# A transformer block on eight cores: output projection read from eight PSUM banks, bias as a matmul of two rows, mean removed beside the chain, token mix later

## The chip, the cores and the metric
The kernel runs on all 8 cores of one Trainium2 chip. Each core computes 4 of the 32 sequences and no core talks to another. The metric is device time in microseconds of the slowest core.

## What is computed
x is 32 sequences of 2048 tokens with 1024 features, float32. The layer norms have no gain or bias.
```python
x = x + LN(attention(LN(x)))      # 16 heads of 64; key j for query i if i-512 <= j <= i
x = x + LN(ffn(LN(x)))
# attention: q, k, v = h @ W.T + b; rotary embedding over all 1024 features of q and k (half-split)
#            softmax(q k / 8) @ v, then @ Wo.T + bo
# ffn: prev = the token before (zeros for the first)
#      xr = mu_r*h + (1-mu_r)*prev;  xk = mu_k*h + (1-mu_k)*prev
#      sigmoid(xr @ Wr.T) * (square(relu(xk @ Wk.T)) @ Wv.T)
```

## The kernel before
A core walks through 16 blocks of 512 tokens (NSEQ*NB iterations of the loop over it). An iteration has four stages on TensorE: values of the block (v_group, 8 groups of 8 matmuls), queries and keys with rotation (rope_pair, 16 groups), attention of 8 pairs of heads into which the 24 matmul groups of the FFN of the block before are woven (scores, attend, ffn_group), and the output projection of four tiles of 128 tokens (wo_tile, 8 groups). The text calls these stages values, rotation, attention and projection, and cuts an iteration at the start of a projection, so that its values and rotation belong to the next block.

Nothing is scheduled by hardware: Sched keeps a list of instructions per engine, and each engine works through its list in order. Order (class at the top, variable od) sets that order: matmul code advances a nominal time (od.step), and od.at(t, f) puts follow-up work into the engines' lists at nominal time t. Slots (variable free) hands out buffers: take returns the token of the last user, on which the next one waits. All plain and transposing DMAs go through SP's queue, in order too. The seven weight matrices go through a ring of three 2 MB buffers; a load is put into SP's list where the code frees the buffer.

After the projection each tile goes through o_chain (before: line 585). The projected tile is evicted with the bias to oa (L572). s1 normalizes it on ScalarE (L591), adds the residual tokens xs on GpSimd into ys (L593), and stores ys to DRAM (yst) for the end of the FFN. s2 and s3 normalize ys into ht (L607), s4 transposes ht into axh. There are two buffers each of oa, xs, ys and ht, so tile 2 uses those of tile 0 and tile 3 those of tile 1. When all four tiles are transposed, mix forms per 128 features the token difference dx on GpSimd (L632) and xr and xk on VectorE (L636), while rope_pair rotates: two products per matmul group on VectorE (L372) into rsc, sums on GpSimd (L379), which free rsc. Statistics are L290 to L292 on VectorE, the reciprocal root two instructions on GpSimd (L293, L294), and the factor nm = -mean*rstd is L298 on VectorE. The ln1_tile function normalizes the tokens of the next block during attention. fold_bias runs in iteration 0 only.

PSUM has eight banks of 512 float32 columns: sA and sB (two banks each; rotation and scores), av0, av1 (attend) and pj0, pj1 (every other group).

## Time and profile before
| | us |
|---|---|
| three runs | 3160.61, 3161.99, 3252.86 |
| median | 3161.99 |
| profiled execution | 3162.49 |
| its span on the slowest core (core 0) | 3159.6 |
| spans of the other cores | 3126.3 to 3157.8 |
| TensorE matmuls busy | 2183.5 (69%) |
| VectorE busy | 1605.2 (51%) |
| ScalarE busy | 965.5 (31%) |
| GpSimd busy | 975.1 (31%) |

All rows are of core 0, in microseconds from the start of its span. A share of busy time is a mean over stages with different limits, so the stages are read one by one, and for each the wait that ends last. A wait for several things is put down to the one that came last.

### The profile page before, as it was taken

What the parts mean: (1) busy time and instruction counts of PE and PEld (TensorE: products, weight loads), DVE (VectorE), ACT (ScalarE), POOL (GpSimd) and SP (SyncE); (2) the same over time, 40 slices, a digit from 0 to 9 for tenths busy, and PEclk for the clock granted to TensorE, in tenths of its full rate; (3) what the DMA queues carried; (4) which work ended last, traced back from release to release, by engine and by line L of the source; (5) the groups of instructions that cost most, each with busy time, mean ns of one, the idle gap of its engine ahead of it and who ended that gap; (6) DMA issues with size and microseconds to landing.
All of it is one profiled execution on the core that took longest, in us unless ns stands there. A gap on an engine that the chain in (4) does not pass through costs nothing.

```text
span 3159.6 us, 40297 instructions; the slowest of 8 cores (3126.3 to 3159.6 us)
## 1 busy us (share of the span) xinstructions
PE 2183.5 (69%) x13222; PEld 943.3 (30%) x13456; DVE 1605.2 (51%) x2952; ACT 965.5 (31%) x1121; POOL 975.1 (31%) x1051
## 2 busy tenths in 40 slices
PE   0064686767877677787867678686877768687765
PEld 0022232332323233232323233242333324233322
DVE  0044555455654546555554556555555555545454
ACT  0012251432414133241612224161532225152331
POOL 0031414233241423324142332514233241414332
PEclk9996898898988889898988989898988889898987
DMA  9944365563646646354654636465564645556352
GB/s 107 162 120 121 120 181 188 144 198 125 181 134 182 190 138 204 132 175 144 186 183 142 213 124 189 130 189 182 147 207 133 194 136 171 173 165 203 111 191 71
DMA packets 287212, 504.48 MB, mean 160 GB/s; under 512 B 214624, under 2 KB 214752, under 8 KB 272224
## 3 DMA queue, kind: packets, MB, share of 16 engines
q1 hardware_dynamic: 286448, 487.22, 50.4%
q0 software_dynamic: 560, 14.68, 4.2%
q8 instruction: 111, 1.82, 0.2%
q14 instruction: 93, 0.76, 0.1%
HBM read 399.07 MB, written 81.79 MB: 152 GB/s over the span
## 4 chain that ended last, share of the span: by engine, by line
PE 24%; DMA 23%; DVE 15%; POOL 15%; issue 9%; another core or an unknown queue 5%; SPq 4%; ACT 3%; DVEq 0%; POOLq 0%; ACTq 0%
DMA xs<-x 15%; PE pj L278 14%; DVE rsc L372 5%; DMA axh<-ht 5%; POOL ys L593 4%; PE av L463 3%; POOL qT L379 3%; DVE xk L636 3%; DMA ys<-yst 3%; PE sB L278 2%; POOL dx L632 2%; POOL ys L549 2%; SPq L180 2%; PE sA L278 2%
## 5 line engine op out<-in xcount | busy, mean ns | idle before, releaser
L426 ACT ACTIVATE P<-sA,neg 128x1024 bf16<-128x1024 f32 (+2 forms) x304 | 310.7, 1022 | 813.3 <-PE sA L419 813.2
L278 PE MATMUL pj<-ring,xr 128*128 128x512 bf16 x1940 | 513.6, 410 | 51.3 <-DVE xr L636 35.5
L278 PE MATMUL pj<-ring,hfm 128*128 128x512 bf16 x1006 | 288.7, 448 | 331.8 <-DMA hfm<-ht 177.5
L293 POOL TENSOR_SCALAR mv<-mv 128x1 f32<-128x1 f32 x256 | 58.0, 226 | 1305.2 <-DVE mv L292 993.1
L278 PE MATMUL pj<-ring,axh 128*128 128x512 bf16 x1002 | 265.4, 420 | 144.9 <-DVE oa L572 110.9
L426 ACT ACTIVATE P<-sB,neg 128x1024 bf16<-128x1024 f32 (+1 forms) x304 | 324.7, 1068 | 98.1 <-PE sB L419 97.8
L278 PE MATMUL sB<-hfm,ring 128*128 128x512 bf16 x1008 | 270.7, 426 | 117.3 <-DVE rsc L372 115.7
L463 PE MATMUL av<-vx,P 128*128 128x65 bf16 x4480 | 194.6, 200 | 179.7 <-DVE P L446 179.7
L278 PEld LDWEIGHTS pj<-ring,xr 128*128 128x128 bf16 x2048 | 193.1, 103 | 305.4 <-issue 142.2
L278 PE MATMUL sA<-hfm,ring 128*128 128x512 bf16 x1001 | 241.6, 393 | 32.5 <-DVE rsc L372 31.3
L278 PEld LDWEIGHTS pj<-ring,hfm 128*128 128x128 bf16 x1024 | 109.8, 111 | 510.2 <-issue 437.8
L278 PE MATMUL pj<-xk,ring 128*128 128x512 bf16 x978 | 240.1, 386 | 5.4 <-issue 4.3
L463 PEld LDWEIGHTS av<-vx,P 128*128 128x128 bf16 x4480 | 167.2, 102 | 242.7 <-issue 234.3
L636 DVE SCALAR_TENSOR_TENSOR xr<-dx,murs,axh 128x512 bf16<-128x512 bf16 x128 | 116.6, 911 | 236.6 <-POOL dx L632 236.6
L591 ACT ACTIVATE oa<-oa,nm,rs 128x1024 f32<-128x1024 f32 x64 | 79.2, 1237 | 487.6 <-DVE nm L298 487.6
L379 POOL TENSOR_TENSOR qT<-rsc 128x512 bf16<-128x512 f32 x128 | 159.3, 1264 | 175.2 <-DVE rsc L372 175.2
L379 POOL TENSOR_TENSOR kT<-rsc 128x512 bf16<-128x512 f32 x128 | 159.3, 1266 | 148.7 <-DVE rsc L372 148.7
L593 POOL TENSOR_TENSOR ys<-oa,xs 128x1024 f32<-128x1024 f32 x64 | 150.1, 2346 | 173.3 <-ACT oa L591 81.5
L549 POOL TENSOR_TENSOR ys<-oa,ys 128x1024 f32<-128x1024 f32 x64 | 150.1, 2345 | 163.3 <-DMA ys<-yst 124.8
L278 PEld LDWEIGHTS pj<-ring,axh 128*128 128x128 bf16 x1024 | 104.8, 106 | 305.3 <-issue 226.6
L632 POOL TENSOR_TENSOR dx<-axh 128x512 bf16<-128x512 bf16 x128 | 145.2, 1145 | 148.8 <-DMA axh<-ht 113.2
L278 PEld LDWEIGHTS sB<-hfm,ring 128*128 128x128 bf16 x1024 | 107.2, 107 | 276.7 <-issue 189.3
(53 smaller groups left out, 2579.0 us busy)
## 6 DMA issues: line engine op xcount, KB each, us to landing
ring<-wv_bf SPq DMA_DIRECT2D x32, 2048.0 KB, 13.0
ring<-wk_bf SPq DMA_DIRECT2D x32, 2048.0 KB, 9.8
xs<-x SPq DMA_DIRECT2D x128, 512.0 KB, 5.4
ring<-wq_bf SPq DMA_DIRECT2D x16, 2048.0 KB, 10.6
ring<-wo_bf SPq DMA_DIRECT2D x16, 2048.0 KB, 9.4
yst<-ys SPq DMA_DIRECT2D x64, 512.0 KB, 4.4
ring<-wr_bf SPq DMA_DIRECT2D x16, 2048.0 KB, 7.9
ys<-yst SPq DMA_DIRECT2D x64, 512.0 KB, 5.8
```

Of the source, the lines that this page charges most:

```text
L180: return sch.op("sync", lambda e: e.dma_start(out=o, in_=i), waits, stream, 16)
L278: tok = mm(lambda e, a=a, b=b, i=i: e.matmul(dst, a, b, start=(i == 0), stop=(i == n - 1)), ws, tok=(i == n - 1))
L293: t3 = pool(lambda e: e.tensor_scalar(mv[k][:, 1:2], mv[k][:, 1:2], eps, None, ALU.add), [t2])
L372: t = dve(lambda e, slot=slot, tab=tabs[q2], src=src, bcol=bcol: e.scalar_tensor_tensor(rsc[:, BS * slot:BS * (slot + 1)], src, bcol, tab[ ...
L379: lambda e, q2=q2, op=op, md=md, dst=dst: e.tensor_tensor(dst[:, BS * md:BS * (md + 1)], rsc[:, BS * 2 * q2:BS * (2 * q2 + 1)], rsc[:, BS ...
L426: t = act(lambda e: e.activation(out=view(buf, BS * s + lo, [[2560, 2], [1, BS - lo]]), in_=view(bankt, lo, [[BS, 2], [1, BS - lo]]), func ...
L463: tm = mm(lambda e, qt=qt, sl=sl, vs=vs, c=c, i=i, last=last: e.matmul(av[hd][:, 65 * qt:65 * (qt + 1)], buf[:, 2560 * hd + BS * sl + 128 ...
L549: tz = pool(lambda e: e.tensor_tensor(ys[sl][:, :], oa[sl][:, :], ys[sl][:, :], ALU.add), [tn, ty])
L591: t6 = act(lambda e: e.activation(out=oa[sl][:, :], in_=oa[sl][:, :], func=AF.Identity, scale=rs[k][:, :], bias=nm[k][:, :]), [t5])
L593: t7 = pool(lambda e: e.tensor_tensor(ys[sl][:, :], oa[sl][:, :], xs[sl][:, :], ALU.add), [t6, tx_res[tj], free.take("y%d" % sl), y_read[sl]])
L632: t1 = pool(lambda e: e.tensor_tensor(dx[sl][:, :], axh[:, PITCH * c + 16:PITCH * c + 528], axh[:, PITCH * c + 15:PITCH * c + 527], ALU.su ...
L636: tk[c] = dve(lambda e, dst=dst, mu=mu: e.scalar_tensor_tensor(dst[:, BS * c:BS * (c + 1)], dx[sl][:, :], mu[:, c:c + 1], axh[:, PITCH * c ...
```

## The change
- The eight banks get names; wo_tile puts its eight groups into eight different banks, v_group too, and rope_pair takes the halves of sA and sB one by one.
- Each projection group begins with a matmul of two ones-rows with the bias as two bfloat16 rows (high part and rest); the eviction L572 goes, and statistics are taken from PSUM.
- o_chain: VectorE forms ys = bank*rstd + xs straight from PSUM, without the mean. The second normalization, which takes any mean off, reads that ys (u6); then another activation adds -mean*rstd in place (u7), and only that result is stored to DRAM.
- mix uses x + (mu-1)*dx, reading from column 16 of a block where it read from column 15. It begins 7.0 us (before 4.0) of nominal time after the last transposes, one feature block every 2.5 (before 2.0).
- ln1_tile takes its statistics and its normalization 1.0 us of nominal time later each.
- fold_bias prepares the two bias rows. In before the bias was a broadcast of 128 rows, loaded at the start.

```diff
+    for i in range(2):
+        for k in range(2):
+            BANK["s%d%d" % (i, k)] = sS[i][:, BS * k:BS * (k + 1)]
+        BANK["av%d" % i] = av[i][:, :]
+        BANK["pj%d" % i] = pj[i][:, :]
+    ALL_BANKS = ["s00", "s01", "s10", "s11", "av0", "av1", "pj0", "pj1"]
...
-    def ln_stats(src, src_tok, eps):
+    def ln_stats(halves, toks, eps):
 
         k = smn[0] % NSM
         smn[0] += 1
-        t = list(src_tok)
-        dve(lambda e: e.bn_stats(stt[k][:, 0:6], src[:, 0:BS]), t)
-        t1 = dve(lambda e: e.bn_stats(stt[k][:, 6:12], src[:, BS:D]))
+        for i in range(2):
+            t1 = dve(lambda e, i=i: e.bn_stats(stt[k][:, 6 * i:6 * (i + 1)], halves[i]), [toks[i]])
...
-            od.at(od.now + 2.0, norm)
-        od.at(od.now + 4.0, stats)
+            od.at(od.now + 3.0, norm)
+        od.at(od.now + 5.0, stats)
...
     def wo_tile(it, tj):
-        sl = tj % 2
         w, wt = cur["wo"]
         if tj < 2:
             tx_res[tj] = load_x(it, tj)
-        t = None
+        banks = ALL_BANKS[2 * tj:2 * tj + 2]
+        toks = []
         for hh in range(2):
             od.run()
-            bk = bank()
-            tm = group(pj[bk][:, :],
-                       [(axh[:, PITCH * md + 16 + 128 * tj:PITCH * md + 16 + 128 * (tj + 1)],
-                         w[:, D * md + BS * hh:D * md + BS * (hh + 1)]) for md in PAIRS],
-                       [free.take("pj%d" % bk), wt], [ax_tok[md] for md in PAIRS])
+            dst = BANK[banks[hh]]
+            mm(lambda e, dst=dst, hh=hh: e.matmul(dst, ones2[:, :], bohl[:, BS * hh:BS * (hh + 1)],
+                                                  start=True, stop=False),
+               [free.take(banks[hh]), t_bob[0], t_one2])
+            for i, md in enumerate(PAIRS):
+                tm = mm(lambda e, dst=dst, hh=hh, md=md, i=i: e.matmul(
+                    dst, axh[:, PITCH * md + 16 + 128 * tj:PITCH * md + 16 + 128 * (tj + 1)],
+                    w[:, D * md + BS * hh:D * md + BS * (hh + 1)], start=False, stop=(i == 7)),
+                    [wt, ax_tok[md]], tok=(i == 7))
             od.step(GROUP)
-            if hh == 0:
-                oa_t[0] = free.take("oa%d" % sl)
-            t = dve(lambda e, bk=bk, hh=hh: e.tensor_tensor(
-                oa[sl][:, BS * hh:BS * (hh + 1)], pj[bk][:, :], bob[:, BS * hh:BS * (hh + 1)], ALU.add),
-                [tm, oa_t[0], t_bob[0]])
-            free.give("pj%d" % bk, t)
+            toks.append(tm)
         wo_done[0] = tm if tj == 3 else None
-        od.at(od.now + 0.8, lambda: o_chain(it, tj, t))
+        od.at(od.now + 0.2, lambda: o_chain(it, tj, banks, toks))
...
-    def o_chain(it, tj, t):
+    def o_chain(it, tj, banks, toks):
         sl = tj % 2
-        k, t2, t4 = ln_stats(oa[sl], [t], EPS)
+        k, t2, t4 = ln_stats([BANK[banks[0]], BANK[banks[1]]], toks, EPS)
 
         def s1():
             t5 = neg_mean_rstd(k, t2, t4)
-            t6 = act(lambda e: e.activation(out=oa[sl][:, :], in_=oa[sl][:, :], func=AF.Identity,
-                                            scale=rs[k][:, :], bias=nm[k][:, :]), [t5])
-            t7 = pool(lambda e: e.tensor_tensor(ys[sl][:, :], oa[sl][:, :], xs[sl][:, :], ALU.add),
-                      [t6, tx_res[tj], free.take("y%d" % sl), y_read[sl]])
-            free.give("oa%d" % sl, t7)
+            ty = free.take("y%d" % sl)
+            for hh in range(2):
+                t7 = dve(lambda e, hh=hh: e.scalar_tensor_tensor(
+                    ys[sl][:, BS * hh:BS * (hh + 1)], BANK[banks[hh]], rs[k][:, :],
+                    xs[sl][:, BS * hh:BS * (hh + 1)], ALU.mult, ALU.add), [tx_res[tj], ty, t4])
+                free.give(banks[hh], t7)
             free.give("x%d" % sl, t7)
             if tj < 2:
                 tx_res[tj + 2] = load_x(it, tj + 2)
-            r0 = 128 * tj
-            yst_tok[(it, tj)] = dma("y%d" % sl, yst[it % 2, r0:r0 + 128, :], ys[sl][:, :], [t7])
+            k2, u2, u4 = ln_stats([ys[sl][:, 0:BS], ys[sl][:, BS:D]], [t7, t7], EPS)
 
             def s2():
-                k2, u2, u4 = ln_stats(ys[sl], [t7], EPS)
-
-                def s3():
-                    u5 = neg_mean_rstd(k2, u2, u4)
-                    u6 = act(lambda e: e.activation(out=ht[sl][:, :], in_=ys[sl][:, :], func=AF.Identity,
-                                                    scale=rs[k2][:, :], bias=nm[k2][:, :]), [u5, free.take("ht%d" % sl)])
-                    y_read[sl] = u6
-                    free.give("y%d" % sl, yst_tok[(it, tj)])
-                    od.at(od.now, s4)
-
-                def s4():
-                    if wo_done[0] is None:
-                        od.at(od.now + 0.5, s4)
-                        return
-                    o = view(axh, 16 + 128 * tj, [[PITCH, 8], [1, 128]])
-                    h2_tok[tj] = dmat("h%d" % sl, o, ht[sl][:, :], [y_read[sl], wo_done[0], col_done[0]])
-                    free.give("ht%d" % sl, h2_tok[tj])
-                    if tj == 3:
-                        ax_ok.clear()
-                        for c in range(8):
-                            od.at(od.now + 4.0 + 2.0 * c, lambda c=c: mix(it, c))
-                od.at(od.now + 2.0, s3)
-            od.at(od.now + 4.0, s2)
-        od.at(od.now + 2.0, s1)
-
-    y_read = [None, None]
+                u5 = neg_mean_rstd(k2, u2, u4)
+                u6 = act(lambda e: e.activation(out=ht[sl][:, :], in_=ys[sl][:, :], func=AF.Identity,
+                                                scale=rs[k2][:, :], bias=nm[k2][:, :]),
+                         [u5, free.take("ht%d" % sl)])
+
+                u7 = act(lambda e: e.activation(out=ys[sl][:, :], in_=ys[sl][:, :], func=AF.Identity,
+                                                bias=nm[k][:, :]), [t5])
+                r0 = 128 * tj
+                yst_tok[(it, tj)] = dma("y%d" % sl, yst[it % 2, r0:r0 + 128, :], ys[sl][:, :], [u7])
+                free.give("y%d" % sl, yst_tok[(it, tj)])
+                od.at(od.now, lambda: s3(u6))
+            od.at(od.now + 4.2, s2)
+
+        def s3(u6):
+            if wo_done[0] is None:
+                od.at(od.now + 0.5, lambda: s3(u6))
+                return
+            o = view(axh, 16 + 128 * tj, [[PITCH, 8], [1, 128]])
+            h2_tok[tj] = dmat("h%d" % sl, o, ht[sl][:, :], [u6, wo_done[0], col_done[0]])
+            free.give("ht%d" % sl, h2_tok[tj])
+            if tj == 3:
+                ax_ok.clear()
+                for c in range(8):
+                    od.at(od.now + 7.0 + 2.5 * c, lambda c=c: mix(it, c))
+        od.at(od.now + 3.0, s1)
 
     def mix(it, c):
         sl = c % 2
         t1 = pool(lambda e: e.tensor_tensor(dx[sl][:, :], axh[:, PITCH * c + 16:PITCH * c + 528],
                                             axh[:, PITCH * c + 15:PITCH * c + 527], ALU.subtract),
                   h2_tok + [free.take("dx%d" % sl), col_done[0]])
-        for dst, mu, tk in ((xr, mus[0], xr_tok), (xk, mus[1], xk_tok)):
+        for dst, mu, tk in ((xr, mum[0], xr_tok), (xk, mum[1], xk_tok)):
             tk[c] = dve(lambda e, dst=dst, mu=mu: e.scalar_tensor_tensor(
                 dst[:, BS * c:BS * (c + 1)], dx[sl][:, :], mu[:, c:c + 1],
-                axh[:, PITCH * c + 15:PITCH * c + 527], ALU.mult, ALU.add), [t1])
+                axh[:, PITCH * c + 16:PITCH * c + 528], ALU.mult, ALU.add), [t1, t_mum])
...
     def fold_bias():
         w, wt = cur["wo"]
+        t_bo = dma("bo", rsc[0:1, 0:D], bo_d[:, :], [free.take("rsc0"), free.take("rsc1")])
         for hh in range(2):
             bk = bank()
             tm = group(pj[bk][:, :],
                        [(view(bvb, md, [[0, 128]]), w[:, D * md + BS * hh:D * md + BS * (hh + 1)]) for md in range(8)],
                        [free.take("pj%d" % bk), wt, t_bvb])
-            t_bob[0] = dve(lambda e, bk=bk, hh=hh: e.tensor_tensor(
-                bob[:, BS * hh:BS * (hh + 1)], pj[bk][:, :], bob[:, BS * hh:BS * (hh + 1)], ALU.add), [tm, t_const])
-            free.give("pj%d" % bk, t_bob[0])
+            row = rsc[0:1, BS * hh:BS * (hh + 1)]
+            t1 = dve(lambda e, bk=bk, row=row: e.tensor_tensor(row, pj[bk][0:1, :], row, ALU.add), [tm, t_bo])
+            free.give("pj%d" % bk, t1)
+            t2 = dve(lambda e, hh=hh, row=row: e.tensor_copy(bohl[0:1, BS * hh:BS * (hh + 1)], row), [t1])
+            lo = rsc[0:1, BS * (2 + hh):BS * (3 + hh)]
+            t3 = dve(lambda e, hh=hh, row=row, lo=lo: e.tensor_tensor(
+                lo, row, bohl[0:1, BS * hh:BS * (hh + 1)], ALU.subtract), [t2])
+            t4 = dve(lambda e, hh=hh, lo=lo: e.tensor_copy(rel[hh][0:1, :], lo), [t3])
+            free.give("rsc%d" % hh, t4)
+            t_bob[0] = dma("bo", bohl[1:2, BS * hh:BS * (hh + 1)], rel[hh][0:1, :], [t4])
```

VectorE's list between the projection and the rotation, tiles 1 and 2 (mv, rs, nm and stt are small statistics tiles; cT, cV, cG, cS are the counters of TensorE, VectorE, GpSimd and ScalarE; x0, y0 and so on those of DMAs into and out of xs0 and ys0). Before:
```order
L298 TENSOR_SCALAR nm1<-mv1,rs1 128x1 [waits cV,cG]
L290 BN_STATS stt2<-ys0 128x6
L291 BN_STATS stt2<-ys0 128x6
L292 BN_AGGR mv2<-stt2 128x2 [waits cV]
L572 TENSOR_TENSOR oa0<-pj1,bob 128x512 [waits cT]
L290 BN_STATS stt3<-oa0 128x6 [waits cV]
L291 BN_STATS stt3<-oa0 128x6
L292 BN_AGGR mv3<-stt3 128x2 [waits cV]
```
and now:
```order
L308 TENSOR_SCALAR nm1<-mv1,rs1 128x1
L301 BN_STATS stt4<-av0 128x6 [waits cT]
L301 BN_STATS stt4<-av1 128x6 [waits cT]
L302 BN_AGGR mv4<-stt4 128x2 [waits cV]
L308 TENSOR_SCALAR nm4<-mv4,rs4 128x1 [waits cV,cG]
L602 SCALAR_TENSOR_TENSOR ys0<-av0,rs4,xs0 128x512 [waits x0,y0]
L602 SCALAR_TENSOR_TENSOR ys0<-av1,rs4,xs0 128x512
L301 BN_STATS stt5<-ys0 128x6 [waits cV]
L301 BN_STATS stt5<-ys0 128x6
L302 BN_AGGR mv5<-stt5 128x2 [waits cV]
L308 TENSOR_SCALAR nm3<-mv3,rs3 128x1
```
The factor of tile 1's second normalization (nm3) now stands behind tile 2's add into ys0, which waits on y0, the store of tile 0.

SP's list over the same four tiles (ring2<-wk_bf is the load of the key weights). Before:
```order
L180 DMA xs0<-x 128x1024 [waits cG]
L180 DMA yst<-ys0 128x1024
L180 DMA xs1<-x 128x1024 [waits cG]
L180 DMA yst<-ys1 128x1024
L180 DMA yst<-ys0 128x1024 [waits cG]
L180 DMA ring2<-wk_bf 128x8192 [waits cT]
L183 DMA_TRANSPOSE axh<-ht0 128x8x128 [waits cS]
L183 DMA_TRANSPOSE axh<-ht1 128x8x128 [waits cS]
L180 DMA yst<-ys1 128x1024 [waits cG]
L183 DMA_TRANSPOSE axh<-ht0 128x8x128 [waits cS]
L183 DMA_TRANSPOSE axh<-ht1 128x8x128 [waits cS]
```
and now:
```order
L189 DMA xs0<-x 128x1024 [waits cV]
L189 DMA xs1<-x 128x1024 [waits cV]
L189 DMA yst<-ys0 128x1024 [waits cS]
L189 DMA yst<-ys1 128x1024 [waits cS]
L189 DMA ring2<-wk_bf 128x8192 [waits cT]
L192 DMA_TRANSPOSE axh<-ht1 128x8x128
L192 DMA_TRANSPOSE axh<-ht0 128x8x128
L189 DMA yst<-ys0 128x1024 [waits cS]
L192 DMA_TRANSPOSE axh<-ht0 128x8x128
L189 DMA yst<-ys1 128x1024 [waits cS]
L192 DMA_TRANSPOSE axh<-ht1 128x8x128
```
The stores of tiles 0 and 1 now wait for ScalarE and stand in front of the key weights; the store of tile 3 stands in front of tile 3's transposes.

VectorE's list where mix meets the rotation. Before:
```order
L636 SCALAR_TENSOR_TENSOR xr<-dx1,murs,axh 128x512 [waits cG]
L636 SCALAR_TENSOR_TENSOR xk<-dx1,muks,axh 128x512
L636 SCALAR_TENSOR_TENSOR xr<-dx0,murs,axh 128x512 [waits cG]
L636 SCALAR_TENSOR_TENSOR xk<-dx0,muks,axh 128x512
L372 SCALAR_TENSOR_TENSOR rsc<-sA,bqs,cosb0 128x512 [waits cT,cs0]
L372 SCALAR_TENSOR_TENSOR rsc<-sA,bqs,sinb0 128x512
L636 SCALAR_TENSOR_TENSOR xr<-dx1,murs,axh 128x512 [waits cG]
L636 SCALAR_TENSOR_TENSOR xk<-dx1,muks,axh 128x512
L372 SCALAR_TENSOR_TENSOR rsc<-sA,bqs,sinb0 128x512 [waits cT]
L372 SCALAR_TENSOR_TENSOR rsc<-sA,bqs,cosb0 128x512
```
and now:
```order
L644 SCALAR_TENSOR_TENSOR xr<-dx1,mum0,axh 128x512 [waits cG]
L644 SCALAR_TENSOR_TENSOR xk<-dx1,mum1,axh 128x512
L381 SCALAR_TENSOR_TENSOR rsc<-sA,bqs,cosb0 128x512 [waits cT,cs0]
L381 SCALAR_TENSOR_TENSOR rsc<-sA,bqs,sinb0 128x512
L381 SCALAR_TENSOR_TENSOR rsc<-sA,bqs,sinb0 128x512 [waits cT]
L381 SCALAR_TENSOR_TENSOR rsc<-sA,bqs,cosb0 128x512
L644 SCALAR_TENSOR_TENSOR xr<-dx0,mum0,axh 128x512 [waits cG]
L644 SCALAR_TENSOR_TENSOR xk<-dx0,mum1,axh 128x512
L381 SCALAR_TENSOR_TENSOR rsc<-sB,bks,cosb0 128x512 [waits cT]
L381 SCALAR_TENSOR_TENSOR rsc<-sB,bks,sinb0 128x512
```
Two mixes (four instructions) stand in front of the first rotation instruction, where there were three, and the four products of a pair of groups stand together.

## Rows read from the trace of the kernel before

**Rows 1.** Four stages from 1771 us: length, busy us (count), clock, DMA share, GB/s.
```profile
1771.06:1798.87 27.81, 16.25 (x63) 6.42 (x65) 13.77 (x29) 3.28 (x3) 13.15 (x14) 0.94 0.73 231
1798.87:1824.12 25.25, 17.39 (x64) 6.84 (x65) 9.91 (x21) 10.00 (x13) 10.37 (x13) 0.86 0.65 198
1824.12:1866.38 42.26, 31.56 (x126) 12.96 (x128) 30.28 (x41) 0.59 (x1) 22.19 (x20) 0.92 0.26 86
1866.38:1954.31 87.93, 72.74 (x630) 33.81 (x641) 47.50 (x96) 50.78 (x56) 14.98 (x20) 0.92 0.60 180
```

**Rows 2.** Page part 5, values and projection: busy, mean | idle, releaser.
```profile
L278 PE MATMUL pj<-ring,hfm 128*128 128x512 bf16 x1006 | 288.7, 448 | 331.8 <-DMA hfm<-ht 177.5
...
L278 PE MATMUL pj<-ring,axh 128*128 128x512 bf16 x1002 | 265.4, 420 | 144.9 <-DVE oa L572 110.9
```

**Rows 3.** Waits of the whole run: us in total, times, longest.
```profile
POOL dx L632 <- DMA axh<-ht: 113.2, 16, 7.9
...
ACT ht L607 <- DMA axh<-ht: 96.7, 15, 7.6
...
POOL ys L593 <- DMA xs<-x: 62.6, 15, 5.2
```

**Rows 4.** Timeline of GpSimd: start, length, instruction, [idle before <-releaser].
```profile
1789.19 2.34 POOL L593 TENSOR_TENSOR ys<-oa,xs 128x1024 f32<-128x1024 f32 x1 [4.51 <-DMA xs<-x]
...
1820.15 2.04 POOL L632 TENSOR_TENSOR dx<-axh 128x512 bf16<-128x512 bf16 x2 [6.15 <-DMA axh<-ht]
```

**Rows 5.** Timeline of VectorE, token mix (L636) and rotation (L372).
```profile
1825.44 0.74 DVE L636 SCALAR_TENSOR_TENSOR xr<-dx,murs,axh 128x512 bf16<-128x512 bf16 x1
...
1827.55 0.74 DVE L372 SCALAR_TENSOR_TENSOR rsc<-sA,bqs,cosb 128x512 f32<-128x512 f32 x1
...
1834.66 1.45 DVE L636 SCALAR_TENSOR_TENSOR xr<-dx,murs,axh 128x512 bf16<-128x512 bf16 x1 [3.08 <-POOL dx L632]
...
1854.53 0.75 DVE L372 SCALAR_TENSOR_TENSOR rsc<-sA,bqs,cosb 128x512 f32<-128x512 f32 x1 [0.86 <-POOL kT L379]
...
1858.67 0.75 DVE L372 SCALAR_TENSOR_TENSOR rsc<-sB,bks,cosb 128x512 f32<-128x512 f32 x1 [0.86 <-POOL qT L379]
...
1869.54 0.74 DVE L372 SCALAR_TENSOR_TENSOR rsc<-sB,bks,cosb 128x512 f32<-128x512 f32 x1
```

**Rows 6.** Timeline of VectorE, second normalization of the last tile.
```profile
1811.32 0.68 DVE L290 BATCH_NORM_STATS2 stt<-ys 128x6 f32<-128x512 f32 x1
...
1812.70 0.21 DVE L292 BATCH_NORM_AGGREGATE mv<-stt 128x2 f32<-128x12 f32 x1
1814.11 0.21 DVE L298 TENSOR_SCALAR nm<-mv,rs 128x1 f32<-128x1 f32 x1 [1.20 <-POOL rs L294]
```

**Rows 7.** Timeline of ScalarE, second normalization of tiles 2 and 3.
```profile
1813.57 1.24 ACT L607 ACTIVATE ht<-ys,nm,rs 128x1024 bf16<-128x1024 f32 x1 [5.51 <-DMA axh<-ht]
1814.71 1.05 ACT L345 CAST vx<-pj 128x512 bf16<-128x512 f32 x2
1815.65 1.25 ACT L607 ACTIVATE ht<-ys,nm,rs 128x1024 bf16<-128x1024 f32 x1
```

**Rows 8.** Tile yst, DMA in both directions.
```profile
DMA to landing us min/median/max: 3.0/5.3/10.1
```

**Rows 9.** Timeline of SP's queue, load of the key weights.
```profile
1803.55 0.39 SPq L180 DMA_DIRECT2D ring<-wk_bf  x1
```

**Rows 10.** Timeline of GpSimd, first pair of rotation additions.
```profile
1831.07 2.49 POOL L379 TENSOR_TENSOR qT<-rsc 128x512 bf16<-128x512 f32 x2 [4.00 <-DVE rsc L372]
```

**Rows 11.** Timeline of VectorE, next block's first tile in attention.
```profile
1887.23 0.69 DVE L290 BATCH_NORM_STATS2 stt<-xs 128x6 f32<-128x512 f32 x1 [5.04 <-DMA xs<-x]
...
1890.10 0.81 DVE L315 TENSOR_SCALAR ht<-xs,mv,rs 128x1024 bf16<-128x1024 f32 x1 [1.27 <-POOL rs L294]
```

**Rows 12.** Source line L636 (ns min/median/max), then list by line.
```profile
L636 DVE SCALAR_TENSOR_TENSOR xr<-dx,murs,axh x128: 734/742/1445, 341.0 to 3103.5; 128x512 bf16<-128x512 bf16 x128
...
L513 DVE TENSOR_TENSOR xr<-rel 128x512 bf16<-128x512 bf16 x128 | 53.0, 418 | 69.3 <-ACT rel L510 69.1
```

More of the change, by code:

```diff
@@ L150, in build_core @@
     rel = [sb("rel%d" % i, [128, BS], BF16) for i in range(2)]
-    bob = sb("bob", [128, D], F32)
+    bohl = sb("bohl", [2, D], BF16)
+    ones2 = sb("ones2", [2, 128], BF16)
+    mum = [sb("mum%d" % i, [128, 8], F32) for i in range(2)]
     tri = sb("tri", [128, 256], BF16)
@@ L356, in rope_pair @@
             bankt = sS[wi]
-            ts = free.take("s%d" % wi)
             for half in range(2):
@@ L382, in rope_pair @@
                         free.give("rsc%d" % q2, rope_tok[(wn, md)])
-            free.give("s%d" % wi, t)
+                free.give("s%d%d" % (wi, half), t)
         free.give("cs%d" % sl, t)
@@ L409, in scores @@
         buf = P[pi % 2]
-        ws = [free.take("s%d" % sl), rope_tok[("wq", md)], rope_tok[("wk", md)]]
+        ws = [free.take("s%d0" % sl), free.take("s%d1" % sl), rope_tok[("wq", md)], rope_tok[("wk", md)]]
         od.run()
@@ L429, in scores @@
             func=AF.Exp, bias=neg4[:, :], scale=0.125), [tm, t_n4])
-        free.give("s%d" % sl, t)
+        free.give("s%d0" % sl, t)
+        free.give("s%d1" % sl, t)
         if s == 2:
```

31 lines of the change are left out of this document (17 added, 14 removed).

## The prediction
> **What bounds the kernel now.** I looked at the cores first (spans 3126 to 3160 us, mean granted clock 0.88 on both dies), then at the busy time of one inner iteration stage by stage [rows 1]. From one output projection to the next it takes 183.3 us: 27.8 for the projection, 25.3 for the values, 42.3 for queries and keys with the rotation, 87.9 for attention with the previous block's FFN. TensorE is the engine to look at: in attention it is busy 72.7 of 87.9 us, while in the first two stages 16.3 and 17.4 us of work fill 53.1. Over the whole run the list by line puts 144.9 us of TensorE idle time before projection matmuls (most of it behind the eviction on L572) and 331.8 before value matmuls, 177.5 of these at the start, where the first tokens arrive [rows 2]. That is what the change aims at: 144.9 + 331.8 - 177.5 = 299 us.
>
> Idle time counts only if the next stage can start sooner, so the last view is the list of waits, and in it the three that return every iteration [rows 3]: the residual add waits for its tokens 15 times, the second normalization on ScalarE waits 15 times for the transposes that free its tile, and GpSimd's first token difference waits 16 times for the transposed output. These waits form a chain beside TensorE. In the iteration that starts at 1771 us I count from the first residual add, 1789.2, as t = 0 [rows 4]. That add waited 4.5 us for tokens whose load is queued behind the 2 MB wq weights. The first difference starts at t = 31.0 [rows 4], the first rotation instruction on VectorE at 38.4, after three of the eight token mixes, and the last ends at 81.1 [rows 5]. Scores follow at once. So the end of the rotation, not TensorE in the two stages before, fixes when attention starts.
>
> **The change part by part.** *Start of the chain.* In the changed order the first add is a VectorE instruction that reads PSUM, and its tokens keep their place in SP's queue behind wq. So t = 0 stays at 1789.2. The projection itself now needs no eviction and runs through; the eight bias matmuls are 8 x 0.25 = 2 us (16.25 us for 64, [rows 1]). All of it is over before t = 0, and then TensorE waits: value group 0 takes the banks of tile 0, which the add frees. The stall of 299 us is therefore moved, and the 2 us cost nothing as long as that wait covers them.
>
> *Chain of the four tiles.* Removed are eight evictions, four 1.24 us activations and four 2.35 us adds on GpSimd. In exchange each tile's store to DRAM follows a new activation that takes the mean off, and tile 2's add writes the same ys buffer as tile 0. It waits for that store to land. In VectorE's new order the factor nm3, on which tile 1's normalization waits, stands behind tile 2's add, and nm5 behind tile 3's. So two store landings enter the chain in series. With the prices of the rows (pair of statistics and aggregate 1.59 us, then 1.20 until the factor, both [rows 6]; 1.24 for an activation, starts 1.15 apart [rows 7]; 0.7 for a 512-column instruction [rows 5]):
> add 0 ends at 1.4; statistics of ys0, 3.0, and of tile 1's banks, 4.6; factor 5.9; add 1, 7.3; its statistics 8.9; nm1, 9.1; the two activations, 11.5. The store: DMAs of this tile, in both directions, land after 3.0 us at the least and 5.3 in the median [rows 8]; the queue is quiet there, so I take 3.5 and 0.1 for the start, 15.1. Add 2, 16.5; statistics 18.1; nm3, 18.3; two activations 20.8; store 1 landed 24.4; add 3, 25.8; statistics 27.4; nm5, 27.6.
> Queued behind the waiting adds are the statistics and factors on VectorE, for which ScalarE waits, and behind ScalarE's activations the value evictions, which TensorE's rotation needs.
>
> *Transposes behind wk.* SP now issues the wk load behind store 1, at t = 21.3; before at 14.4 [rows 9]. The transposes of tiles 0 and 1 follow it in the queue. Before, from the wk issue (1803.55) until the freed ht tile let the activation start (1813.57, [rows 7]) 10.0 us passed. With the same and 1.2 for the transposes' changed order, tile 2's normalization starts at 32.5, not 27.7. Two activations each for tiles 2 and 3 and, between them, two value evictions (0.94 from 1814.71 to 1815.65, [rows 7]) end at 38.2. Tile 3's store now stands in front of tile 3's transposes. From the end of the activation to the first difference it was 3.25 us (1816.90 to 1820.15, [rows 4, 7]); with 1.4 for the store ahead: 42.9, against 31.0.
>
> *Mix and rotation.* Two mixes now stand before the first rotation instruction, three before. Two took from 1820.15 to 1825.44, 5.3 us [rows 4, 5]. So rotation starts at 48.2, against 38.4. From there it took 42.7 us before. Now six mixes, not five, stand between, and four of them behind a pair of GpSimd additions. GpSimd starts its pair 2.2 us after the first of four rotation instructions (two additions 2.5 us, [rows 10]), then comes the difference, 1.0 [rows 4]; so such a mix starts 5.8 after the four began, which are over after 2.65. The 3.1 us are a stall that stood twice in the old order (3.08 at 1834.66, [rows 5]). Walked through with 0.66 per instruction, key rotation 0 starts at 7.9, query rotation 1 at 16.4, key 1 at 24.3, query 2 at 32.7; then the four without mixes follow 4.14 apart (1854.53 to 1858.67) and the last ends 3.3 after its start: 32.7 + 3 x 4.14 + 3.3 = 48.4. The rotation ends at 96.6, against 81.1: 15.5 us later.
>
> *Next block's normalization.* In attention VectorE waits for tokens (5.04 at 1887.23) and then another 1.27 for the factor, and 0.81 for the instruction, before it masks the scores TensorE needs [rows 11]. The new order puts the mask ahead of these: 2.0 us back in each iteration.
>
> *Rest.* Aligned reads: mix reads column 16 where it read column 15. Its instruction takes 0.74, a 16-bit two-input one without the odd column 0.42 [rows 12]; at best 16 x 0.32 = 5.1 us per iteration, at worst nothing; I take nothing, since the one that has the same operation is the nearest. The Trainium skill (VectorE: DVE Perf Modes, "Mode 2×_1P — pack two bf16 into one 32-bit read") makes two results per cycle depend on 16-bit data at unit step and 4-byte alignment; by it the new start could halve the time. Its table of tiers names tensor_tensor and not this operation. The Trainium skill (Vector Engine (DVE) Microarchitecture Reference, "5.1 Performance modes — why throughput varies by op and dtype") found on the chip that alignment makes no difference, by which the old start lost nothing. No run here shows the aligned form. The bias fold, once, has six more VectorE instructions, at 0.7, and a small transfer, at most 3.0 [rows 8]; beside matmuls I take 5 us, bounds 0 and 7. The broadcast of the bias that goes, 0.5 MB ahead of the first tokens, may give back as much as such a transfer takes, 3 to 5 us [rows 8], or nothing; I take nothing.
>
> **Sum.** 15 iterations x (15.5 - 2.0) = 202; the last, which has no rotation, 42.9 - 31.0 = 12; the fold 5. The profiled execution took 3162.5 us (span 3159.6 and 2.9 around it; median of the runs 3162.0), so 3162.5 + 219 = 3380 us (rounded), 7% slower.
> Bounds: if the transposes don't wait behind wk, each of 16 iterations loses 4.8 us less: 3303. If the stores land in 5.3 us, as that median, twice 1.8 more, and wk takes 3 us longer: 16 x 6.6 more, 3486.
>
> **Rivals.** *The stall goes (faster).* TensorE's 299 us become time, because all eight banks let projection and values run together. For it: these are the longest stalls that recur on TensorE. Against: [rows 5] show TensorE's next stage tied to VectorE, and the first difference, not the values, releases it. 3162.5 - 299 + 16 x 2 = 2895 us.
> *The later mix fits the gaps (no change).* Place: VectorE's wait between two sets of rotation instructions, 4.14 - 2.65 = 1.5 us, in which a mix of 1.4 fits. If GpSimd has each difference ready, rotation ends at 48.2 + 7 x 4.14 + 3.3 = 80.5, 0.6 before the old end, and with the 2.0 above 15 x 2.6 = 39 are won and 17 lost: 3140 us. It decides once differences run ahead of the additions on GpSimd. The order says otherwise; for it stands that GpSimd is busy in only 22.2 of the 42.3 us [rows 1].
> *The aligned mix runs at double rate.* The chain is late as forecast but 16 x 5.1 = 82 us come back: 3298 us.
>
> **How the numbers follow.** Forecast, 0.78: the order fixes who stands behind whom, the rows fix the prices; its own range is 3300 to 3490. Double rate 0.05, also slower. The gaps 0.09: within 2%, which is about what a measurement here can tell from no change. The stall goes: 0.08. So faster 0.08, same 0.09, slower 0.83. The range, 3240 to 3490, leaves out the last two cases and what lies above the upper bound.
>
> **What would show it.** Right: VectorE's third and fourth pair of adds wait for a store (3 to 4 us, twice per iteration), the first difference some 43 us after the first add, mixes waiting 3 us for GpSimd four times per rotation, a period near 197 us, and TensorE without waits in the projection but with longer ones before values and in the rotation. Wrong: a first difference before t = 35, a rotation of under 45 us from its first instruction, or an attention stage that shrinks by more than 3 us.

## The result, and the profile after

The changed kernel takes 3321.3 us (median of 4 runs, 3319.2 to 3323.6) where the kernel before, run beside it on the same chip, takes 3162.0 (3160.6 to 3172.0): a ratio of the means of 1.0494, interval 1.0467 to 1.0522. It is 5% slower; 3380 was forecast, in a range from 3240 to 3490. All times and ratios here leave out executions that a lower granted clock on a die made over 1% longer; e8_x_early and e11_dx_ahead have one other execution each, so their times stand without an interval, and of their profiles only the undisturbed die of e11_dx_ahead is used.

The four stages of an inner iteration of the changed kernel, in the columns of [rows 1]:

```profile
1843.01:1862.59 19.58, 17.27 (x74) 6.41 (x74) 7.16 (x13) 0.00 (x0) 6.31 (x7) 1.00 0.78 276
1862.59:1890.84 28.25, 17.58 (x66) 6.84 (x65) 15.66 (x35) 5.03 (x5) 5.52 (x14) 0.88 0.47 137
1890.84:1953.40 62.56, 36.71 (x129) 13.72 (x127) 31.93 (x44) 7.83 (x11) 23.90 (x22) 0.86 0.34 99
1953.40:2035.00 81.60, 70.75 (x640) 32.51 (x640) 43.85 (x94) 50.80 (x56) 14.93 (x20) 0.94 0.68 187
```

The projection is 8 us shorter and nearly all work (17.3 of 19.6). The values are 3 us longer for the same 17.6 us of work, attention is 6 us shorter, and the rotation takes 62.6 us where it took 42.3: 20 us of new loss stand in one stage. Its waits, over the whole run [rows 3]:

```profile
DVE xr L644 <- POOL dx L640: 431.5, 76, 17.3
POOL dx L640 <- DMA axh<-ht: 234.1, 16, 16.5
PE sA L289 <- DVE rsc L381: 206.3, 45, 8.2
ACT ht L613 <- DMA axh<-ht: 193.2, 16, 13.5
...
DVE ys L602 <- DMA yst<-ys: 88.6, 32, 3.5
...
PE av L289 <- DVE ys L602: 61.1, 14, 5.2
PE pj L289 <- DVE ys L602: 60.5, 15, 6.0
...
DVE ys L602 <- DMA xs<-x: 49.6, 15, 4.7
...
PE sB L289 <- DVE ys L602: 31.6, 14, 2.6
...
PE sA L579 <- DMA axh<-ao: 18.2, 12, 2.4
```

GpSimd's and ScalarE's waits for the transposes have doubled (113.2 and 96.7 before), and a wait of VectorE for a store is new, 32 times, twice an iteration. TensorE's own waits now stand before the values, for the adds that free its banks (L602), and in the rotation (sA and sB, for L381). VectorE's timeline of the same iteration, which answers to [rows 5], shows the adds (L602), the mixes (L644) and the rotation (L381):

```profile
1861.37 1.41 DVE L602 SCALAR_TENSOR_TENSOR ys<-sA,rs,xs 128x512 f32<-128x512 f32 x2 [2.62 <-DMA xs<-x]
...
1875.76 1.41 DVE L602 SCALAR_TENSOR_TENSOR ys<-av,rs,xs 128x512 f32<-128x512 f32 x2 [2.29 <-DMA yst<-ys]
...
1884.70 1.41 DVE L602 SCALAR_TENSOR_TENSOR ys<-pj,rs,xs 128x512 f32<-128x512 f32 x2 [2.82 <-DMA yst<-ys]
...
1906.29 1.44 DVE L644 SCALAR_TENSOR_TENSOR xr<-dx,mum,axh 128x512 bf16<-128x512 bf16 x1 [17.06 <-POOL dx L640]
...
1909.64 0.74 DVE L381 SCALAR_TENSOR_TENSOR rsc<-sA,bqs,cosb 128x512 f32<-128x512 f32 x1
...
1915.42 1.44 DVE L644 SCALAR_TENSOR_TENSOR xr<-dx,mum,axh 128x512 bf16<-128x512 bf16 x1 [3.07 <-POOL dx L640]
...
1956.58 0.74 DVE L381 SCALAR_TENSOR_TENSOR rsc<-sB,bks,cosb 128x512 f32<-128x512 f32 x1
```

With t = 0 at 1861.37 the adds of tiles 2 and 3 come at 14.4 and 23.3 (forecast 15.1 and 24.4), the first rotation instruction at 48.3 (48.2), its end at 95.9 (96.6). Four mixes of this rotation wait 3.07 or 3.08 us for GpSimd; the row at 1915.42 is the first. The wk load and the third tile's normalization, which answer to [rows 9] and [rows 7], on SP's queue and on ScalarE:

```profile
1881.86 0.38 SPq L189 DMA_DIRECT2D ring<-wk_bf  x1
```
```profile
1895.32 1.24 ACT L613 ACTIVATE ht<-ys,nm,rs 128x1024 bf16<-128x1024 f32 x1 [13.47 <-DMA axh<-ht]
```

They stand at t = 20.5 and 34.0 (forecast 21.3 and 32.5). Source line L644, the aligned mix (minimum, median, maximum in ns), answers to [rows 12]:

```profile
L644 DVE SCALAR_TENSOR_TENSOR xr<-dx,mum,axh x128: 734/751/1445, 354.5 to 3261.2; 128x512 bf16<-128x512 bf16 x128
```

Alignment changed nothing (734/742/1445 before).

### The profile page after: what moved, and what is told of

The parts are those of the page before. It is cut to its first block, busy times and chain, and to the rows that moved or that the text cites. A ratio compares the mean times of both kernels' runs of the same rounds, so it can differ in the third digit from the quotient of the medians.

```text
span 3317.0 us, 40497 instructions; the slowest of 8 cores (3284.6 to 3317.0 us)
## 1 busy us (share of the span) xinstructions
PE 2277.3 (69%) x13584; PEld 946.5 (29%) x13584; DVE 1588.9 (48%) x2961; ACT 950.4 (29%) x1121; POOL 816.2 (25%) x987
## 4 chain that ended last, share of the span: by engine, by line
PE 24%; DMA 23%; DVE 19%; POOL 10%; issue 9%; another core or an unknown queue 5%; SPq 4%; ACT 4%; DVEq 0%; POOLq 0%; ACTq 0%
DMA xs<-x 13%; PE pj L289 12%; DMA axh<-ht 6%; DVE rsc L381 6%; DVE stt L301 4%; PE av L473 3%; PE sA L289 3%; DVE xk L644 3%; POOL qT L388 3%; POOL kT L388 3%; POOL dx L640 3%; DMA ys<-yst 2%; SPq L192 2%; ACT ys L617 2%
## 5 line engine op out<-in xcount | busy, mean ns | idle before, releaser
L289 PE MATMUL pj<-ring,xr 128*128 128x512 bf16 x2048 | 532.4, 409 | 52.5 <-DVE xr L644 51.5
L289 PE MATMUL sA<-hfm,ring 128*128 128x512 bf16 x1024 | 320.0, 479 | 260.9 <-DVE rsc L381 206.3
L644 DVE SCALAR_TENSOR_TENSOR xr<-dx,mum,axh 128x512 bf16<-128x512 bf16 x128 | 127.2, 994 | 431.5 <-POOL dx L640 431.5
L613 ACT ACTIVATE ht<-ys,nm,rs 128x1024 bf16<-128x1024 f32 x64 | 79.4, 1240 | 879.9 <-DVE nm L308 686.7
L289 PE MATMUL sB<-hfm,ring 128*128 128x512 bf16 x1024 | 255.8, 402 | 92.5 <-DVE rsc L381 92.5
L473 PE MATMUL av<-vx,P 128*128 128x65 bf16 x4480 | 189.8, 198 | 148.8 <-DVE P L456 148.6
L289 PEld LDWEIGHTS sA<-hfm,ring 128*128 128x128 bf16 x1024 | 115.8, 117 | 458.1 <-issue 398.9
L388 POOL TENSOR_TENSOR kT<-rsc 128x512 bf16<-128x512 f32 x128 | 159.3, 1265 | 196.5 <-DVE rsc L381 196.5
L301 DVE BATCH_NORM_STATS2 stt<-xs 128x6 f32<-128x512 f32 x128 | 82.3, 685 | 240.2 <-DMA xs<-x 240.2
L428 PE MATMUL sB<-qT,kT 64*128 64x512 bf16 (+3 forms) x896 | 127.7, 335 | 86.5 <-DVE rsc L381 58.8
L289 PE MATMUL sA<-ring,hfm 128*128 128x512 bf16 x256 | 59.6, 387 | 179.4 <-DMA hfm<-ht 176.6
L448 DVE TENSOR_TENSOR P<-P,tri 128x1536 bf16<-128x1536 bf16 (+1 forms) x128 | 126.4, 988 | 79.4 <-ACT P L435 78.7
```

Of the source, the lines that this page charges most:

```text
L289: tok = mm(lambda e, a=a, b=b, i=i: e.matmul(dst, a, b, start=(i == 0), stop=(i == n - 1)), ws, tok=(i == n - 1))
L301: t1 = dve(lambda e, i=i: e.bn_stats(stt[k][:, 6 * i:6 * (i + 1)], halves[i]), [toks[i]])
L388: lambda e, q2=q2, op=op, md=md, dst=dst: e.tensor_tensor(dst[:, BS * md:BS * (md + 1)], rsc[:, BS * 2 * q2:BS * (2 * q2 + 1)], rsc[:, BS ...
L428: tm = mm(lambda e, c=c, ks=ks, po=po, hd=hd, qlo=qlo, qhi=qhi: e.matmul(bankt[:, BS * hd + qlo:BS * hd + qhi], ks[po:po + 64, BS * md + 1 ...
L448: P_tok[pi % 2] = dve(lambda e: e.tensor_tensor(r, r, m, ALU.mult), [t, t_const])
L473: tm = mm(lambda e, qt=qt, sl=sl, vs=vs, c=c, i=i, last=last: e.matmul(av[hd][:, 65 * qt:65 * (qt + 1)], buf[:, 2560 * hd + BS * sl + 128 ...
```

## The experiments

Each ran beside the kernel before, on the same chip. The table gives means over 13 inner iterations (the third to the fifteenth stretch between two projections), from the timelines of one core, core 0 for before, core 5 for e11_dx_ahead and core 1 for the others: the first token difference and the first rotation instruction, both from the projection's first matmul; the rotation's length on VectorE; from its end to the next projection ("attention"); the period; the median time; and the ratio to the kernel before run beside it, with its interval. Between the cores of one run the period differs by up to 2 us; over all eight cores it is 182.0 before and 191.8 after, attention 83.4 and 79.6.

| kernel | difference | rotation starts | lasts | attention | period | time | ratio |
|---|---|---|---|---|---|---|---|
| before | 48.5 | 55.9 | 43.1 | 83.7 | 182.7 | 3162.0 | |
| after | 60.2 | 64.7 | 47.8 | 79.8 | 192.2 | 3321.3 | 1.049 |
| e1_store_off | 58.0 | 62.5 | 47.7 | 79.6 | 189.8 | 3296.3 | 1.043 (1.038 to 1.049) |
| e2_wk_late | 55.8 | 60.3 | 47.7 | 79.8 | 187.8 | 3255.3 | 1.030 (1.027 to 1.034) |
| e3_both | 52.7 | 57.2 | 47.7 | 81.4 | 186.3 | 3208.9 | 1.017 (1.013 to 1.020) |
| e7_wk_last | 50.4 | 54.9 | 47.8 | 80.6 | 183.3 | 3175.9 | 1.006 (1.005 to 1.008) |
| e4_ln1_old | 60.3 | 64.8 | 47.7 | 81.8 | 194.4 | 3359.4 | 1.064 (1.061 to 1.067) |
| e6_before_ln1 | 48.0 | 55.4 | 43.1 | 82.1 | 180.6 | 3131.1 | 0.990 (0.988 to 0.993) |
| e5_mix_old | 59.4 | 66.8 | 43.1 | 80.3 | 190.2 | 3292.5 | 1.043 (1.041 to 1.044) |
| e8_x_early | | | | | | 3133.1 | |
| e9_mix_late | 67.6 | 48.6 | 57.8 | 80.1 | 186.6 | 3234.1 | 1.023 (1.021 to 1.026) |
| e10_all | 54.6 | 40.4 | 53.0 | 79.6 | 173.0 | 3042.7 | 0.963 (0.961 to 0.964) |
| e11_dx_ahead | 59.8 | 49.7 | 54.4 | 80.5 | 184.5 | 3203.3 | |
| e12_all_dx | 55.6 | 40.5 | 46.7 | 80.0 | 167.2 | 2942.4 | 0.931 (0.929 to 0.934) |

**Stores and the weight load.** e1_store_off:
```diff
+        yb, yn, yq = (ys[sl], "y%d" % sl, "y%d" % sl) if tj < 2 else (oa[sl], "oa%d" % sl, "o%d" % sl)
...
-            ty = free.take("y%d" % sl)
+            ty = free.take(yn)
```
with yb in place of ys[sl] in the rest of o_chain, and the stores on yq.

> The changed kernel with the new rows of token tiles 2 and 3 in the two buffers of the feed-forward output (free in this stretch) and their stores on semaphores of their own, so that the third and fourth residual add no longer wait for a store to land. My theory is that the stores are only the first of two waits in a row: behind them stands the load of wk, 2 MB, which the sync engine issues ahead of the token tiles' transposes and which fills the DMA queues. Then the third add comes 2 to 3 us earlier, the weight load with it, and the last transposes and the first token difference of an iteration 2 to 3 us earlier (about 40 instead of 42.6 us after the first add): 16 times 2.7 us less, about 3278 us. Rival: the stores are the main cost of the later token mix; taking them off gives 6 us or more an iteration, 3217 us or less.

e2_wk_late frees wo's place in s3, once two transposes are listed, and no longer behind the last projection tile (the rest of the edit resets the count and takes the places of wq and wk later in the program):
```diff
+            ndone[0] += 1
+            if ndone[0] == 2:
+                free_weight("wo", pend_wo[0])
...
-        free_weight("wo", tw)
+        pend_wo[0] = tw
```

> The changed kernel with the sync engine's load of wk listed behind the transposes of token tiles 0 and 1 instead of ahead of them (the stores' waits stay). By my theory the load ahead of the transposes is the larger part: without it the third tile's normalization is no longer held by its buffer, the first token difference comes at about 37.5 instead of 42.6 us after the first add, and the time falls by 16 times 5 us, to about 3241 us. A danger on the same side of the ledger: wk lands later, and the keys' first group in the rotation could wait for it. Rival: the load takes nothing from the transposes, the time stays at 3321 us.

e3_both has both edits, e7_wk_last both with 4 in place of 2.

> Both edits together: tiles 2 and 3 in other buffers, and the load of wk behind the first two transposes. My theory is that the two waits stand in series, each hiding part of the other, so that both together take the first token difference back to where it stood in the kernel before, 31 to 33 us after the first add: 16 times 10 us less, about 3160 us. Rival: the two add up only (2.7 and 5 us an iteration), 3198 us. A second rival, by which the later token mix is set by its own place in the order of the work and not by these waits, gives 3300 us or more.

> The changed kernel with tiles 2 and 3 in other buffers and the load of wk listed behind all four transposes of an iteration, not behind the first two alone. With two ahead of it the first token difference stood 35.6 us after the first add, 3.8 us later than in the kernel before. My theory is that those 3.8 us are still the weight load, which shares the queues with the last two transposes: the difference then comes at 32 to 33 us and the time is 3215 less 16 times 3, about 3165 us. Rival: the load had long stopped mattering there, and 3215 us stays. Second rival: wk lands after the rotation wants it, and TensorE's wait for it gives the gain back or more: 3215 to 3260 us, with waits of the keys' groups on the ring.

The waits of ScalarE's third normalization and of the first difference for the transposes, in e1_store_off:
```profile
POOL dx L641 <- DMA axh<-ht: 283.7, 16, 19.5
ACT ht L614 <- DMA axh<-ht: 193.0, 16, 13.8
```
In e2_wk_late, where ScalarE's list has no wait for the transposes left:
```profile
POOL dx L646 <- DMA axh<-ht: 162.2, 16, 11.9
```
In e3_both, and then in e7_wk_last:
```profile
POOL dx L647 <- DMA axh<-ht: 212.6, 16, 14.5
...
ACT ht L616 <- DMA axh<-ht: 80.8, 16, 6.7
```
```profile
POOL dx L647 <- DMA axh<-ht: 174.8, 16, 12.2
PE sB L289 <- DMA ring<-wk_bf: 166.5, 15, 12.4
...
ACT ht L616 <- DMA axh<-ht: 82.3, 16, 6.5
```
Without the stores' waits ScalarE still waits 193 us for the transposes, and with the load behind the first two transposes that wait is gone, though the stores' waits stay (85.2 us): the load is the larger of the two. The difference comes 2.2 us earlier in e1 and 4.4 in e2 (2.6 and 4.6 over all eight cores), near the 2.7 and 5 of my theory. Both rivals (6 us for the stores, nothing for the load) fall. In e3 my idea that the two hide part of each other falls: the difference moves 7.5 us, little more than 2.2 + 4.4 (7.1 over all cores), and the time (3209) lies nearer the additive 3198 than 3160. e7 shows why something was left: behind all four transposes the load gives another 2.3 us, and the time comes to 3176. There the keys' matmuls wait 11 us an iteration for wk and it costs nothing, because VectorE sets the rotation's pace (47.8 us as before). These edits together give back 145 of the 159 us. Not all of that was new cost: the kernel before lists the load ahead of its transposes too, and no run lists it late there.

**The first layer norm's shift.** e4_ln1_old on the changed kernel, e6_before_ln1 the other way on the kernel before (there with the first block's second pair of tiles 1 us later too):
```diff
-            od.at(od.now + 3.0, norm)
-        od.at(od.now + 5.0, stats)
+            od.at(od.now + 2.0, norm)
+        od.at(od.now + 4.0, stats)
```

> The changed kernel with the first layer norm's statistics and normalization back at their earlier planned places (4 and 2 us instead of 5 and 3), all else as changed. In the kernel before the change the shift alone took 30 us off (some 2 us an iteration). My theory is that it is worth the same here, and that the other 2 us of attention's 4 come from something else: 3321 + 15 times 2 = 3351 us. Rival: the shift is the whole of attention's gain here: 15 times 4, 3381 us. Second rival: in the changed kernel it is worth nothing, 3321 us.

> The kernel before the change, with only the first layer norm's statistics and normalization planned 1 us later each (and the prologue's second pair of tiles 1 us later with them), as the change does it. By the theory that this shift is what makes attention about 4 us shorter in each iteration of the changed kernel, the time of the kernel before falls by 2 to 4 us in some 15 iterations: 3105 to 3135 us. Rival: attention's gain comes from the changed projection or from the rotation ending later, and the shift alone changes nothing: 3162 us, within 6.

e6 falls to 0.990 of before, e4 rises by 38 us to 3359: 2.0 us of attention come back (81.8 against 79.8; 2.3 over all cores) and 0.2 elsewhere in the period. The theory holds (3351 forecast), and the shift is half or a little more of attention's 3.9 us. Another 1.4 show in TensorE's waits before the projection, in the kernel before and then after:
```profile
PE pj L278 <- DVE oa L532: 22.5, 16, 2.3
```
```profile
PE pj L289 <- DVE oa L542: 0.9, 1, 0.9
```
The first projection group used to wait for the FFN's last product to leave its bank, 1.4 us an iteration; now it begins on another. That these 1.4 us explain attention's shrinking is read from the trace; no run changes the bank alone. The last 0.5 us is not settled, and the cores differ by more than that.

**The mix's place.** e5_mix_old and e9_mix_late change one line:
```diff
-                    od.at(od.now + 7.0 + 2.5 * c, lambda c=c: mix(it, c))
+                    od.at(od.now + 4.0 + 2.0 * c, lambda c=c: mix(it, c))
```
with 20.0 + 2.0 in e9_mix_late.

> The changed kernel with the token mix back at its earlier planned places (4.0 + 2.0 us a slice instead of 7.0 + 2.5). My theory is that the later place costs little by itself: the rotation becomes 3 to 5 us shorter, and starts 2 to 3 us later since more of the mixes stand ahead of it on the vector engine; 16 times 1.7 us less, about 3294 us. Rival: the place of the mix is the main cost of the change; with it undone most of the 159 us comes back, 3220 us or less. On the other side, if the mixes queued ahead hold the rotation's first group by the whole of the later token difference, 3330 us or more.

> The changed kernel with the token mix planned later still: 20.0 + 2.0 us a slice in place of 7.0 + 2.5, so that some 12 of the rotation's 32 instructions stand ahead of the first mix on the vector engine, all else as changed. In the changed kernel three mix instructions stand ahead of the rotation's first one, so the rotation, whose matmuls could start when the values end (some 47 us after the projection's start), waits for the first token difference and starts at 64.7 us. My theory is that this order, with a difference that comes late, is the real price of the change: the rotation then starts at about 49 us, its 12 instructions fill the time to the difference at 60 us, and it ends 10 to 18 us earlier. 16 times 13 less: about 3110 us, range 3030 to 3160, faster than the kernel before or the same. Rival: what is saved ahead of the mixes is lost behind them (the feed-forward's first group needs all eight), and the time stays within 30 us of 3321. Second rival: the mix's place was as good as any, and later is worse, 3350 us or more.

e5 came out as forecast to 2 us (3292.5): a rotation 4.7 us shorter that starts 2.1 later. e9's rotation starts at 48.6, as forecast, but lasts 10 us longer: GpSimd, too, now has the rotation's sums ahead of the differences, and the first comes at 67.6. 87 us are won, not 210.

**Versions that beat both.** e8_x_early is e7_wk_last with the first two residual tiles loaded before attend(it, 7, 0):
```diff
-        if tj < 2:
-            tx_res[tj] = load_x(it, tj)
...
+        for tj in range(2):
+            tx_res[tj] = load_x(it, tj)
         attend(it, 7, 0)
```

> The same kernel as e7_wk_last with the loads of the first two residual tiles issued ahead of the last two heads of attention and so ahead of the 2 MB load of wq. In the changed kernel the first add waits 3.3 us an iteration for that tile (49.6 us in 15 waits). My theory is that the whole chain behind the first add moves forward by these 3.3 us: 3165 less 16 times 3.3, about 3112 us, below both kernels. Rival: the add only waits for its statistics instead, or TensorE's own order (values after the projection) sets the rotation, and less than 1 us an iteration is gained: 3150 to 3165 us.

With 3133.1 in one execution, 43 us under e7_wk_last, it lies between theory and rival; one run doesn't settle more. e10_all has e1's buffers, e9's mix, the residual loads just ahead of the FFN's last two groups, and lists the load of wk behind the second projection tile's entries:
```diff
+            if tj == 1:
+                pos = len(sch.ops["sync"])
+        if used[0] + 2 < len(use_list):
+            free_weight("wo", tw)
+            sch.ops["sync"].insert(pos, sch.ops["sync"].pop())
```

> A version meant to beat both kernels: the changed kernel with tiles 2 and 3 in other buffers, the first two residual tiles loaded ahead of wq, wk loaded as soon as the projection's last matmul has freed its place (ahead of the stores and the transposes), and the token mix at 20.0 + 2.0 us a slice. By my theory the values end some 33 us after the projection's start, the token difference comes at about 45 us, the rotation starts at 35 and ends at 78 (102.6 in e7_wk_last): 3176 less up to 16 times 20, 2850 to 2900 us. Rival: the early weight load delays the next residual tiles or the keys wait for it, half of that is lost: about 3020 us. Second rival: attention gives the gain back, since the feed-forward's and the first layer norm's loads meet there: 3150 us.

3042.7 us, 3.7% faster than before, near the first rival: the rotation starts at 40 and not at 35, and lasts 53. Its VectorE timeline has the stall that the prediction priced, four times:
```profile
1561.62 1.44 DVE L643 SCALAR_TENSOR_TENSOR xr<-dx,mum,axh 128x512 bf16<-128x512 bf16 x1 [3.08 <-POOL dx L639]
...
1570.76 1.44 DVE L643 SCALAR_TENSOR_TENSOR xr<-dx,mum,axh 128x512 bf16<-128x512 bf16 x1 [3.08 <-POOL dx L639]
```
e11_dx_ahead (on the changed kernel) and e12_all_dx (on e10_all) cut the mix in two, so that a difference is issued ahead of its use:
```diff
-        for dst, mu, tk in ((xr, mum[0], xr_tok), (xk, mum[1], xk_tok)):
+        od.at(od.now + 3.0, lambda: mix2(it, c, t1))
+
+    def mix2(it, c, t1):
+        sl = c % 2
+        for dst, mu, tk in ((xr, mum[0], xr_tok), (xk, mum[1], xk_tok)):
```

> The changed kernel with each mix cut in two: GpSimd's difference stays at its planned place (7.0 + 2.5 us a slice), its two vector instructions are planned 3.0 us behind it, so that rotation instructions stand between them. In the traces a pair of mixes costs the vector engine a wait of some 3.1 us for GpSimd, which has the key or query sums of the rotation (2.5 us a pair) ahead of the difference; four such waits an iteration. My theory is that these waits, not the vector engine's own work (32 + 16 instructions, some 36 us), make the rotation 47.8 us long, and that the mixes no longer stand ahead of its first instruction: both together end the rotation 8 to 14 us earlier, 16 times 11 less, about 3145 us (3100 to 3195). Rival: the vector engine is bound by its own work and by the late difference; the wait moves to the rotation's instructions (their buffers are freed by the same GpSimd) and 3280 to 3321 us stays.

> e10_all (3043 us) with the mix cut in two in the same way, at 20.0 + 2.0 us a slice and 3.0 us behind. In e10_all the trace shows four waits of 3.08 us for GpSimd's difference in one rotation, which lasts 53.0 us with 36 us of vector work in it. By my theory 8 to 12 us of each rotation go: 16 times 10 less, about 2880 us (2850 to 2920). Rival: the waits come back at the rotation's own instructions, and 3000 to 3043 us stays.

e12 is the best, 2942.4 us (three executions, 2939.5 to 2946.4), 6.9% faster than the kernel before. e11 has 3203.3 against 3145 forecast. They gain 118 and 100 us where I expected 176 and 163. The list by line of e10_all and of e12_all_dx says where the rest went (busy, mean ns | wait):
```profile
L643 DVE SCALAR_TENSOR_TENSOR xr<-dx,mum,axh 128x512 bf16<-128x512 bf16 x128 | 137.3, 1072 | 196.1 <-POOL dx L639 196.1
L643 DVE SCALAR_TENSOR_TENSOR xk<-dx,mum,axh 128x512 bf16<-128x512 bf16 x128 | 99.3, 776 | 0.0
```
```profile
L647 DVE SCALAR_TENSOR_TENSOR xr<-dx,mum,axh 128x512 bf16<-128x512 bf16 x128 | 151.0, 1180 | 13.7 <-POOL dx L639 13.7
L647 DVE SCALAR_TENSOR_TENSOR xk<-dx,mum,axh 128x512 bf16<-128x512 bf16 x128 | 149.7, 1170 | 0.0
```
The wait is gone (196.1 to 13.7, 11.4 us an iteration), but the mixes themselves take 64.1 us more, 4.0 an iteration. The rotation becomes 6.3 us shorter.

## Why the prediction was right, and which terms were off

Forecast was +13.5 us an iteration (15.5 less 2.0); measured is a period of 192.2 against 182.7, +9.5. The 15 periods together are 142.2 us longer, the last iteration from its projection to the end 13.3 (forecast 12), the time to the first projection 2.1 (forecast 5, for the fold): 157.6, against 157.4 between the two spans and 159.3 between the times. Of the 4.0 us that the period was put too high, the rotation's end has 2.6 and attention 1.9, and 0.6 goes the other way, since the first add stands that much further from the projection's start. As 15 x 4.0 = 60, they are the whole of the 59 us by which the time was missed.

*Start of the chain, stall moved: right.* TensorE runs through the projection (18.2 us of waits in all, and 6.4 once for the bias row, where it was 144.9) and then waits before values and in the rotation. Before values it waits as long as before, 153 us for the adds (61.1 + 60.5 + 31.6) where it was 154 (331.8 - 177.5). What was saved in the projection turns up, and more, in the rotation, by the list by line of the kernel before and then of the changed one (busy, mean ns | idle):
```profile
L278 PE MATMUL sB<-hfm,ring 128*128 128x512 bf16 x1008 | 270.7, 426 | 117.3 <-DVE rsc L372 115.7 <-issue 0.9
...
L278 PE MATMUL sA<-hfm,ring 128*128 128x512 bf16 x1001 | 241.6, 393 | 32.5 <-DVE rsc L372 31.3
```
```profile
L289 PE MATMUL sA<-hfm,ring 128*128 128x512 bf16 x1024 | 320.0, 479 | 260.9 <-DVE rsc L381 206.3 <-ACT vx L355 54.6
L289 PE MATMUL sB<-hfm,ring 128*128 128x512 bf16 x1024 | 255.8, 402 | 92.5 <-DVE rsc L381 92.5
```
That is 353 us where it was 150. The first add still waits for tokens behind wq (49.6 us), at nearly the same distance from the projection's start as before (17.4 against 16.8).

*Stores in the chain: right, a little high.* Two waits an iteration, 88.6/32 = 2.8 us each where 3 to 4 were forecast; e1 gives 2.4 us of period.

*Transposes behind wk: right.* The step had 4.8 us. e2 shows 4.4 for the load ahead of the first two transposes; e7 shows 2.3 more for the last two, which the step did not price. The kernel before, too, had the load ahead of them [rows 9]; how much of these 6.7 us is new, no run shows.

*Mix and rotation: mechanism right, increase mis-sized.* The first rotation instruction stands 47.3 us behind the first add (64.7 - 17.4; forecast 48.2), the rotation lasts 47.8 (48.4), with the four waits for GpSimd. Its end moved by 12.9 us and not 15.5: 0.9 and 0.6 are these two differences, and 1.1 is that the iteration I walked through, ending at 81.1, lay under the mean of 82.2 ((55.9 - 16.8) + 43.1).

*Next block's normalization: mis-sized.* The step that gave "2.0 us back in each iteration" was right for what it priced (e4: 2.0). But attention gave 3.9. The step *Start of the chain* counted the new banks only where they move the stall, not where the first projection group no longer waits for the FFN's last product (1.4). Part of this is only moved, since the first add waits for its tokens all the same and stands 0.6 us further behind the projection's start. With a shrinkage of more than 3 us this part fails by the prediction's own test.

*Rivals.* The stall did not become time: of the 299 us those before values stayed, and those of the projection moved on to the rotation. The mix did not fit the gaps, since the differences do not run ahead of the sums on GpSimd; e12, where they come ahead of their use, shows that the mechanism is real and that it is worth some 6 us a rotation. Its rotation of 46.7 us is still far from the 32.3 (80.5 - 48.2) that this rival's sum needs. Double rate falls by the trace. The Trainium skill (Vector Engine (DVE) Microarchitecture Reference, "5.1 Performance modes — why throughput varies by op and dtype") has it that 4-byte alignment makes no difference to operations in a packed mode, and its list of these does not name this one. Here the new start made no difference (751 ns against 742), which agrees, but it tests no packed mode.
